# One PSUM bank each for transposed rows and outputs in the expert tiles of a macaron block

## What was changed

The transposed rows of every tile go to bank 0 and the outputs of every tile to bank 1, so that a tile's transpose waits for the copy of the tile before in place of the one two before, and a tile's down matmuls wait for VectorE's read of the tile before in place of the one two before. Banks 6 and 7 aren't used by the tiles any more. The small transpose and matmul that prepare the projection between the first expert step and attention move from bank 1 to bank 0. The order of the instructions on every engine stays as it was.

```diff
                 def x_transpose(t):
                     n = K0 + t
                     pe.wait_ge(xs_in[n % R_XS], 16 * (n // R_XS + 1))
-                    if n >= 2:
-                        pe.wait_ge(xsT_ready, n - 1)
-                    nc.tensor.transpose(PS[:, n % 2, 0:P], Xs[:, n % R_XS, P:2 * P], I[:]).then_inc(xsT_ps, 1)
+                    if n >= 1:
+                        pe.wait_ge(xsT_ready, n)
+                    nc.tensor.transpose(PS[:, 0, 0:P], Xs[:, n % R_XS, P:2 * P], I[:]).then_inc(xsT_ps, 1)
...
-                    if n >= 2:
-                        pe.wait_ge(y_ready, n - 1)
+                    if n >= 1:
+                        pe.wait_ge(y_ready, n)
                     for c in range(FC):
-                        last = nc.tensor.matmul(PS[:, 6 + n % 2, 0:P], HsT[:, n % 2, c, :],
+                        last = nc.tensor.matmul(PS[:, 1, 0:P], HsT[:, n % 2, c, :],
                                                 W2[:, ds(e * D_FF + c * P, P)], start=(c == 0), stop=(c == FC - 1))
...
-            nc.tensor.transpose(PS[:, 1, 0:P], Wp[:, 0:P], I[:]).then_inc(wpT_ps, 1)
+            nc.tensor.transpose(PS[:, 0, 0:P], Wp[:, 0:P], I[:]).then_inc(wpT_ps, 1)
             pe.wait_ge(wpT_ready, 1)
-            nc.tensor.matmul(PS[:, 1, P:P + N_EXP], WpT[:], WrC, start=True, stop=True).then_inc(wpr_ps, 1)
+            nc.tensor.matmul(PS[:, 0, P:P + N_EXP], WpT[:], WrC, start=True, stop=True).then_inc(wpr_ps, 1)
...
-                    copy(XsT[:, n % 2, :], PS[:, n % 2, 0:P]).then_inc(xsT_ready, 1)
+                    copy(XsT[:, n % 2, :], PS[:, 0, 0:P]).then_inc(xsT_ready, 1)
...
-                    nc.vector.scalar_tensor_tensor(out=Ys[:, n % R_YS, :], in0=PS[:, 6 + n % 2, 0:P], scalar=0.5,
+                    nc.vector.scalar_tensor_tensor(out=Ys[:, n % R_YS, :], in0=PS[:, 1, 0:P], scalar=0.5,
```

More of the change, by code:

```diff
@@ L820, in _ @@
             act.wait_ge(wpT_ps, 1)
-            copy(WpT[:], PS[:, 1, 0:P]).then_inc(wpT_ready, 1)
+            copy(WpT[:], PS[:, 0, 0:P]).then_inc(wpT_ready, 1)
             inverse_deviation(1)
@@ L1110, in _ @@
             dve.wait_ge(wpr_ps, 1)
-            nc.vector.tensor_copy(Wp[:, P:P + N_EXP], PS[:, 1, P:P + N_EXP]).then_inc(wpr_ready, 1)
+            nc.vector.tensor_copy(Wp[:, P:P + N_EXP], PS[:, 0, P:P + N_EXP]).then_inc(wpr_ready, 1)
             reload(1)
```

## The program it belongs to

```python
x = x + 0.5 * ffn(layernorm(x), Wr, br, W1, b1, W2, b2)
x = x + attn(layernorm(x), wq, wk, wv, wproj, g_rms)
x = x + 0.5 * ffn(layernorm(x), Wr, br, W1, b1, W2, b2)

def ffn(x, ...):        # D_MODEL 128, D_FF 512, 8 experts, top 1
    expert_idx = argmax(x @ Wr.T + br)
    h = relu(x @ W1[e].T + b1[e])
    y = h @ W2[e].T + b2[e]
    return y[expert_idx]
```

## Where the time went without the edit

| | |
|---|---|
| median of 3 runs | 597.53 us (594.77 to 598.96) |
| the profiled execution | 599.49 us, its span 597.6 us |
| TensorE matmuls busy | 493.5 us, 83% of the span |
| TensorE weight loads busy | 358.5 us, 60% |
| VectorE busy | 367.3 us, 61% |
| ScalarE busy | 365.5 us, 61% |
| GpSimd busy | 294.5 us, 49% |
| granted TensorE clock, mean | 0.911 of full speed |

### Profiler output for the unedited kernel

One profiled execution on the slowest core, in us unless ns is written; L12 is line 12 of the kernel. 1 busy time (PEld: TensorE's weight loads), 2 busy tenths in 40 slices (PEclk: granted clock), 3 DMA queues, 4 the chain that ended last, 5 costly groups with the idle time before them and its releaser, 6 DMA issues.

```text
span 597.6 us, 13470 instructions
## 1 busy us (share of the span) xinstructions
PE 493.5 (83%) x4207; PEld 358.5 (60%) x4207; DVE 367.3 (61%) x902; ACT 365.5 (61%) x824; POOL 294.5 (49%) x398
## 2 busy tenths in 40 slices
PE   7977999996799999999999999987704967768592
PEld 6736999973445555555555555554303867657592
DVE  5284666644776788888888888875284434333341
ACT  3734667632535788888888888776683434444340
POOL 5006545406984676778665555200004466656552
PEclk9989999999955899999999999999955878898887
DMA  8953333211000000000000000000063111111100
GB/s 237 350 186 88 83 94 101 65 33 36 22 15 14 12 12 12 12 12 12 8 2 3 2 4 3 3 2 2 2 211 114 42 55 55 55 54 56 49 22 1
DMA packets 27205, 31.99 MB, mean 54 GB/s; under 512 B 5326, under 2 KB 23669, under 8 KB 26882
## 3 DMA queue, kind: packets, MB, share of 16 engines
q1 hardware_dynamic: 21122, 18.54, 9.6%
q0 software_dynamic: 6016, 12.60, 7.5%
HBM read 19.64 MB, written 13.50 MB: 55 GB/s over the span
## 4 chain that ended last, share of the span: by engine, by line
PE 66%; DVE 12%; issue 7%; ACT 6%; another core or an unknown queue 3%; DMA 2%; POOL 1%; ACTq 1%; POOLq 0%; SPq 0%; DVEq 0%
PE PS L525 15%; PE PS L538 11%; PE PS L654 10%; PE PS L617 9%; DVE Smax L1157 5%; PE PS L602 5%; PE PS L587 3%; PE PS L639 2%; PE PS L486 2%; PE PS L515 2%; ACT QkT L735 1%; PE PS L664 1%; DVE AtCol L1012 1%; ACT Pt L828 1%
## 5 line engine op out<-in xcount | busy, mean ns | idle before, releaser
L1157 DVE TENSOR_REDUCE Smax<-PS 128x4 f32<-128x1024 f32 x128 | 156.5, 1223 | 46.4 <-PE PS L617 44.0
L359 POOL DMA_INDIRECT Xs<-rows,TokI x78 | 79.1, 1014 | 150.5 <-DVE TokI L1030 103.3
L828 ACT ACTIVATE Pt<-PS 128x1024 f32<-128x1024 f32 x128 | 128.4, 1034 | 5.1 <-PE PS L639 4.4
L525 PE MATMUL PS<-Pt 128*128 128x128 f32 x624 | 98.6, 306 | 32.5 <-ACT Pt L735 26.6
L525 PEld LDWEIGHTS PS<-Pt 128*128 128x128 f32 x624 | 84.5, 210 | 40.0 <-ACT Pt L735 30.1
L784 ACT ACTIVATE Pt<-PS,Bs 128x128 f32<-128x128 f32 x156 | 48.7, 363 | 94.6 <-PE PS L525 61.2
L538 PE MATMUL PS<-W,Pt 128*128 x624 | 89.8, 290 | 0.3 <-issue 0.2
L1053 DVE TENSOR_SCALAR Pt<-PS,Bs 128x128 f32<-128x128 f32 x156 | 47.5, 346 | 62.0 <-PE PS L525 39.3
L538 PEld LDWEIGHTS PS<-W,Pt 128*128 128x128 f32 x624 | 82.0, 205 | 1.6 <-issue 0.8
L617 PE MATMUL PS<-QkT 24*128 24x256 f32 x512 | 65.7, 334 | 11.3 <-DVE Smax L1157 7.7
L617 PEld LDWEIGHTS PS<-QkT 24*128 24x128 f32 x512 | 41.7, 197 | 48.6 <-ACT Pt L828 17.3
(11 more groups left out here) (143 smaller groups left out, 691.0 us busy)
## 6 DMA issues: line engine op xcount, KB each, us to landing
rows<-XX SPq DMA_DIRECT2D x16, 512.0 KB, 4.4
mid<-Pt SPq DMA_DIRECT2D x39, 64.0 KB
XX<-x SPq DMA_DIRECT2D x8, 256.0 KB, 5.1
W<-w1T SPq DMA_DIRECT2D x1, 2048.0 KB, 7.7
W<-w2T SPq DMA_DIRECT2D x1, 2048.0 KB, 12.6
Xs<-rows,TokI POOLq DMA_INDIRECT x78
QkT<-NmaxT SPq DMA_DIRECT2D x64, 4.0 KB
out<-Pt,TokI POOLq DMA_INDIRECT x39
```

The source lines that it names most:

```text
L359: pool.indirect_dma_start(Xs[:, u, :], None, rows, bass.IndirectOffsetOnAxis(ap=TokI[:, t:t + 1], axis=0), bounds_check=N_TILES * P - 1, o ...
L525: last = nc.tensor.matmul(PS[:, 2 + 2 * (n % 2) + c // 2, (c % 2) * P:(c % 2 + 1) * P], Ws[:, n % R_WS, c * P:(c + 1) * P], XsT[:, n % 2, ...
L828: nc.scalar.activation(Pt[:, m % 2, 2 * pair:2 * pair + 2, :, :].rearrange("p h c t -> p (h c t)"), PS[:, score_bank(m, pair):score_bank(m ...
L1157: nc.vector.tensor_reduce(Smax[:, b % 2, :, at:at + 33:32].rearrange("p t h -> p h t"), PS[:, max_bank(m, pair):max_bank(m, pair) + 2, :]. ...
```

## Timing with the edit

Run time went up by 1.3%.

The changed kernel takes 604.95 us (median of 4 runs, 603.77 to 607.03) where the kernel before takes 598.25 us over its 4 runs: a ratio of 1.0127, with an interval from 1.0075 to 1.0178. That is 6.7 us more. Its profiled execution took 603.77 us; the span is 601.9 us against 597.6 us.

What follows compares the result with a forecast made beforehand. The prediction took the tensor engine to bound the first expert stage, with the second ragged. It summed 597.5 us, 0.6 for the stage ends and 1.5 for late second-stage reads to 599.6 us, range 596.0 to 604.5 us.

Steps and rivals of the forecast that it cites:

- no change as the likeliest case: Whole kernel: a time within 1% of the kernel before, chance 0.78; faster by over 1% 0.04, slower 0.18.
- The transposed rows are free: Transpose of each tile: its new wait costs nothing, since the up matmuls ahead on TensorE already wait for that copy.
- Steady tiles lose nothing: Steady first stage: VectorE's read ends 0.22 us before the down matmuls begin to load weights, so nothing is lost.
- The end of each stage: Last two groups of down matmuls, back to back: the 283 ns read laid bare, about 0.3 us a stage, 0.6 in all.
- The cause of the late reads: Second stage: VectorE's read waits for a buffer that a scatter must empty, 9 times for 13.2 us in all.
- The second stage's cost: Down matmuls behind late reads in the second stage: nine events cost at most 4.5 us, part vanishes; 1.5 us taken.
- An event in the second stage: Second stage, read at 536.98 us: down matmuls start after it, pushing the up matmuls from 537.91 to 538.4, 0.5 us.
- The way to a clear loss that was named: Second stage: delays feed back through gathers and scatters, 39 tiles lose 0.28 us each, 11 us, 608.5 us; slower by over 1%: 0.18.

## Review

### Why the prediction was wrong

The forecast was 599.6 us, within 596.0 to 604.5, with no change as the likeliest case. The kernel took 604.95 us, 1.27% more than before. The step that failed is the price of the late reads in the second expert stage, 1.5 us in the forecast, and what it rests on. **The main cause is the down matmuls' new wait for VectorE's read of the tile directly before, in the few places, most of them in the second expert stage, where that read comes late and TensorE now stands idle for 0.6 to 2.7 us until it is done.** That wait alone, put into the kernel before with both of its output banks kept, made it 603.29 us against 596.94 (1.0098), with 15.8 us of TensorE idle ahead of the down matmuls in 11 places. The changed kernel had 13.2 us in 10; the kernel before had 1.0 us of any idle time there. That idle time isn't the loss itself: in the second stage 11.3 us of it came, while TensorE's idle time ahead of the up matmuls fell from 29.4 us to 19.3 us.

**The transposed rows are free: right, as far as the runs can tell.** They were said to cost nothing, since the up matmuls ahead of the transpose wait for the same copy. With that part of the change alone the kernel took 596.81 us (1.0002, 0.9970 to 1.0035).

**Steady tiles lose nothing: right but for 0.3 us.** In the first stage the read was forecast to end before the next down matmuls need it. After the change one such read ends at 89.31 us, and the down matmuls begin to load at 89.75. But the slack isn't the same in every tile: in the kernel before, one tile's down matmuls started at 62.56 us and the read of the tile before ended only at 62.70. Such tiles now wait for a moment. The changed kernel's up matmuls stood 0.50 us behind those of before at 59.42 us, 0.69 us at 90.07 and 0.80 us at 126.79, so that 33 steady tiles lost 0.3 us.

**The end of each stage: right in kind, too small.** There two groups of down matmuls stand back to back, and the read between them was forecast to be laid bare. The 0.3 us a stage was the read alone. The timeline of the changed kernel at the end of the first stage:

```profile
129.73 0.29 DVE L1066 SCALAR_TENSOR_TENSOR Pt<-PS,Xs 128x128 f32<-128x128 f32 x1 [0.34 <-PE PS L538]
130.27 0.97 PEld L538 LDWEIGHTS PS<-W,Pt 128*128 128x128 f32 x8 [0.76 <-issue]
130.27 1.15 PE L538 MATMUL PS<-W,Pt 128*128 x8 [0.58 <-DVE Pt L1066]
```

The read ends at 130.02 and the down matmuls start 0.25 us after that. The step from VectorE's end to TensorE's start was left out of the sum. TensorE stood idle for 0.58 us in each stage (the second's last wait is 0.58 us too), 1.2 us in all; 0.18 us had stood there in the first stage before, so that about 1.0 us came and not 0.6.

**The cause of the late reads: wrong.** The prediction said that in the second stage VectorE waits for a buffer that a scatter must empty. With a fourth buffer for finished tiles the idle time of unnamed release ahead of the read was 17.2 us in the kernel before (13.2 us with three), and the time stayed (597.70 us). The kernel before has such a read in the first stage too, where no scatter runs and no buffer had yet been used. Its timeline:

```profile
51.36 1.15 PE L538 MATMUL PS<-W,Pt 128*128 x8
...
54.40 0.29 DVE L1066 SCALAR_TENSOR_TENSOR Pt<-PS,Xs 128x128 f32<-128x128 f32 x1 [1.80 <-PE PS L538]
54.49 0.62 ACT L784 ACTIVATE Pt<-PS,Bs 128x128 f32<-128x128 f32 x2 [1.76 <-PE PS L525]
...
55.34 1.16 PE L525 MATMUL PS<-Pt 128*128 128x128 f32 x8 [0.93 <-ACT Pt L735]
```

This is the read of the very first tile. Its down matmuls are over at 52.51 us by their record, and the read starts at 54.40. The same trace holds times at which TensorE's signals (semaphores) rose; they are matched here to its matmuls by their order. The signal of these down matmuls, `y_ps`, rose at 54.38 us. That of the up matmuls that end at 53.41 rose at 54.47, just ahead of ScalarE's relu, that of the transpose behind them at 54.50, and the next down matmuls' at 54.59. So TensorE's signals came late all together and in order; VectorE's read was one of the waiters, and so was ScalarE's relu. In the second stage it is the same: around the read that starts at 536.98 us the signals rose at 536.95, 537.05, 537.08 and 537.17 us, for matmuls that end at 531.46, 533.94, 534.05 and 535.01 us by their records. In the first stage of the kernel before, 33 of the 34 recorded signals of up matmuls stand within 0.1 us of the matmuls' end; in the second 19 of 37, with the others up to 4.2 us behind. What holds the signals wasn't isolated by a run and stays open. What a run did show is that in the second stage it goes with the scatters: with plain stores in their place no read there was late by an unnamed release, and TensorE's matmuls stood idle for 0.2 us there in place of 29.4 us.

**The second stage's cost: 1.5 us was forecast, 4.4 us came.** This is the term that was mis-sized most. In six profiled executions, one each of six kernels, all with their scatters, the stretch from the second stage's first to its last read was 120.5, 118.9 and 118.8 us in the three without the new wait (before, one bank for the transposed rows alone, four buffers for finished tiles) and 122.4, 123.8 and 125.1 us in the three with it (the whole change, the wait alone, the whole change with four buffers): means of 119.4 and 123.8 us. TensorE's idle time in it rose less than the new wait, from 29.4, 29.5 and 29.0 us to 30.6, 34.6 and 33.4 us. The first stage's last read started at 130.0 to 130.2 us without the wait and at 131.2 to 131.5 us with it, 1.3 us later, of which only 0.3 had been forecast. Together that is 5.7 us, of the 6.7 by the medians (6.4 us with the wait alone). Three things were missed. The late read of the first stage, at 54.4 us, was left out: it now holds the down matmuls until 54.92 us, and the next up matmuls move from 55.34 to 55.91 us. An event in the second stage was priced at 0.5 us, without the 0.25 us from read to matmul; and then two thirds of the cost, 3.0 of 4.5 us, were supposed to vanish in waits for transfers and in reads that aren't behind the down matmuls, without a row to show it. And only the 9 reads of unnamed release were counted, where in the second stage of the kernel before 13 more (12.2 us) had waited with the down matmuls as the named releaser, among them waits of about 2 us. Seven waits in the middle of the stage at the 0.57 us by which the first stage's event moved the next up matmuls, and 0.58 us at the end, give an estimate of 4.6 us, near what came. The single pair of before and after alone would give 1.9 us (120.5 to 122.4 us), so the size of this term is known no better than to a few us.

**The way to a clear loss that was named: a loss came, but not by that way.** The delays were to feed back through the gathers and scatters, so that every one of the second stage's 39 tiles loses the read's 0.28 us, 11 us in all. The wait shows in 8 places of that stage, not 39, and the loss is about half. A loss of over 1% was given a chance of 0.18, and the range stopped 0.45 us short of the measured median.

**That the wait can't be dropped with the bank kept** is what makes one bank dear. The outputs of every tile lie at the same place of the bank, so that without it a tile would overwrite outputs that haven't been read. The Trainium skill, *PSUM — Partial Sum Buffer*, "PSUM bank collisions raise a hardware error", says that a matmul that writes a bank while another engine reads it in the same partitions raises an error, at whatever addresses of the bank, so that the guard must be kept by bank. No run here tried it. With two banks the down matmuls didn't wait for these reads at all, since they went into the other bank.

### What to carry to other kernels

Before a buffer between two engines is cut from two to one, look not at the median slack of a tile but at the late readers: list the starts of the reader with the idle time ahead of them, whatever their named releaser, and ask for each whether the writer is already ahead. To the read itself add the hand-over from reader to writer (0.25 us here). The new wait is not the cost: look whether it takes the place of idle time that the engine had a moment later, as most of it did here. And one stage's clean cadence says nothing of a stage with other traffic. Where another wait ahead of the instruction already covers the new one, as the up matmuls' did for the transposed rows, the second bank can be given away: it cost nothing that ten runs could tell.

### What the runs showed of the hardware

A signal of finished matmuls can come far behind the end that the trace gives them: 1.9 us in the first stage of the kernel before (end at 52.51 us, signal at 54.38), 5.5 us in its second (531.46 and 536.95), and 2.7 us in the changed kernel's (499.74 and 502.47). The signals of the up matmuls and the transpose behind them come late with it, in their order and within about 0.2 us. The Trainium skill, *Perfetto Trace Analysis*, "Tensor Engine Instruction (MATMUL, LD_WEIGHTS)", has two things that bear on this: the end of a matmul in a profile is computed from its size, and its signal goes out only when PSUM has acknowledged the writes. The trace agrees in that end and signal are apart. By that, the records can't show whether the matmuls themselves or only their signals were held; they show that TensorE's next matmuls have starts in between. What holds the signals stays open.

The scatters were far costlier than their busy time. GpSimd spent 39.4 us of busy time on them; with plain stores instead the whole kernel fell from 598.62 us to 546.57 us, by 52 us, and the second stage from 120.5 us to 76.7 us between its first and last read, close to the first stage's cadence of 2.04 us a tile (38 steps are 77.5 us). TensorE's idle time of 29.4 us in the second stage went with them, all but 0.2 us.
